# Two more experts of a token tile in full words, and the second tile's steps at other places

## The edit

Experts 4 and 5 of the first tile are taken in full words too, so six of eight are. The weight roundings (`split`) of an expert pair are asked for at steps 0, 1, 5, 6, 7, 8, 9, 10 in place of 0, 1, 1, 2, 4, 5, 5, 7, for the experts 6, 7, 0, 1, 2, 3, 4, 5 in place of 4, 5, 6, 7, 0, 1, 2, 3; steps 8 and on belong to the second tile. Of the second tile's steps qkv, `turn_a`, the projection, the second norm, and the transposes behind it are asked for one expert sooner, the others as before.

```diff
-SECOND_TILE = [0, 0, 1, 2, 2, 3, 5, 5, 5, 6, 6, 6]
+SECOND_TILE = [0, 0, 1, 1, 2, 3, 4, 4, 5, 5, 6, 6]
...
-FIRST_IN_PARTS = 4
+FIRST_IN_PARTS = 6
 
 SPLITS = list(range(FIRST_IN_PARTS, E)) + list(range(FIRST_IN_PARTS))
-SPLIT_AFTER = [0, 1, 1, 2, 4, 5, 5, 7]
+SPLIT_AFTER = [0, 1, 5, 6, 7, 8, 9, 10]
```

## What the kernel has to compute

```python
hn = layernorm(x, ln1_w, ln1_b)
qkv = hn @ in_proj_w.T + in_proj_b              # attention over the 4 batches, causal
attn = softmax(where(causal, q @ k / sqrt(16), -inf)) @ v
x1 = x + attn @ out_proj_w.T + out_proj_b
hn2 = layernorm(x1, ln2_w, ln2_b)
gates = top2(softmax(hn2 @ router_w.T))         # dense over the 8 experts, zero for the others
hmid = gelu(einsum('th,ehf->tef', hn2, w1))     # 8 experts, 256 -> 512 -> 256
y = einsum('tef,efh->th', hmid * gates, w2)
return x1 + y
```

## Baseline

| | |
|---|---|
| median of 3 runs | 326.41 us (323.06 to 327.49) |
| profiled execution | 323.61 us; span of its slowest core, core 0, 321.8 us |
| TensorE busy, 248.00 to 288.64 us (rest of the first tile) | 33.9 of 40.6 us |
| TensorE busy, 288.64 to 318.60 us (second tile) | 29.87 of 29.96 us, granted clock 1.00 |
| TensorE's granted clock, 255.40 to 261.50 us | 0.72 |
| VectorE busy, 248.00 to 288.64 and 288.64 to 318.60 us | 35.8 and 14.7 us |
| VectorE's steps from the sum of the exponentials to the weighted values (L1353 to L1360), second tile | 269.52 to 273.36 us |
| ScalarE's scale and shift of the second tile (L988) | from 255.57 us, 0.80 us |
| TensorE idle ahead of its transposes at 279.73, the router at 281.07, expert 7's transposes at 288.64 us | 0.74, 0.90, 1.54 us |

### One profiled run, no edit

The page is one execution under the profiler, slowest core; times in us unless marked ns, Lnnn a source line. Parts: engine busy times, 40 slices in busy tenths (PEclk is TensorE's granted clock), DMA queues, the critical chain, the costliest instruction groups (busy, mean ns, idle before and its releaser), DMA issues.

```text
span 321.8 us, 5704 instructions; the slowest of 8 cores (310.5 to 321.8 us)
## 1 busy us (share of the span) xinstructions
PE 271.0 (84%) x1996; PEld 204.9 (64%) x1996; DVE 192.5 (60%) x491; ACT 167.7 (52%) x339; POOL 43.0 (13%) x71
## 2 busy tenths in 40 slices
PE   7768699989487977896997869698968699779995
PEld 5536577867265765684876657566545257569995
DVE  1477556566154353746456676679684799897333
ACT  1356156645362624342785624676862778865331
POOL 1455322441102003000000000001000100000000
PEclk9798879979558997999799989999997989999999
DMA  6918999599944713300001401999000000000000
GB/s 166 311 47 167 300 247 301 143 231 279 277 100 109 200 53 98 133 0 2 0 2 45 163 2 41 334 320 339 16 2 0 4 0 0 0 2 15 4 0 16
DMA packets 26123, 35.95 MB, mean 112 GB/s; under 512 B 2800, under 2 KB 18800, under 8 KB 25968
## 3 DMA queue, kind: packets, MB, share of 16 engines
q1 hardware_dynamic: 23312, 28.52, 30.6%
q0 software_dynamic: 2048, 6.29, 7.9%
q10 hardware_dynamic: 736, 0.79, 0.9%
HBM read 27.01 MB, written 8.59 MB: 111 GB/s over the span
## 4 chain that ended last, share of the span: by engine, by line
PE 52%; DVE 26%; issue 10%; DMA 5%; ACT 3%; POOL 1%; SPq 1%; ACTq 1%; POOLq 0%; DVEq 0%
PE bank L766 8%; PE bank L779 7%; PE bank L794 6%; PE bank L787 5%; PE bank L717 5%; PE bank L903 5%; PE bank L882 3%; PE bank L810 3%; DMA biases<-in_const 3%; DVE probs L1265 3%; DVE w_low L1378 3%; PE bank L845 2%; DMA scr_rel<-rel 2%; DVE w_low L1374 2%; PE bank L888 1%
## 5 line engine op out<-in xcount | busy, mean ns | idle before, releaser
L1044 ACT ACTIVATE probs<-probs,small 128x512 f32<-128x512 f32 x64 | 45.8, 716 | 7.5 <-DVE small L1265 7.2
L794 PE MATMUL bank<-const,probs 128*128 128x128 f32 (+2 forms) x256 | 45.2, 280 | 3.8 <-ACT turned_p L932 3.1
L794 PEld LDWEIGHTS bank<-const,probs 128*128 128x128 f32 (+2 forms) x256 | 32.2, 145 | 21.0 <-issue 11.9
L932 ACT ACTIVATE turned_p<-bank 128x352 f32<-128x352 f32 (+1 forms) x58 | 30.1, 520 | 22.5 <-PE bank L794 22.2
L1265 DVE CUSTOM_DVE_ANT_0 probs<-bank,skew 128x512 f32<-128x512 f32 x32 | 20.8, 688 | 8.6 <-PE bank L717 8.4
L674 POOL DMA_DIRECT2D skew<-scr_rel x32 | 19.0, 600 | 45.9 <-DVE small L1265 32.5
L653 POOL TENSOR_SCALAR small<-small 128x1 f32<-128x1 f32 (+1 forms) x11 | 2.4, 219 | 169.1 <-DVE small L1159 169.1
L1265 DVE CUSTOM_DVE_ANT_0 probs<-bank,mask_f 128x512 f32<-128x512 f32 x32 | 21.7, 689 | 5.4 <-PE bank L717 5.1
L717 PE MATMUL bank<-keys,query 32*128 32x512 f32 x192 | 19.3, 446 | 5.0 <-ACT rel L942 2.5
L779 PE MATMUL bank<-wv_high,ctx_high 128*128 128x256 f32 x64 | 20.0, 312 | 2.8 <-DVE attended L1284 1.8
L766 PE MATMUL bank<-ctx_high,wk_high 128*128 128x512 f32 x32 | 16.7, 520 | 5.8 <-issue 5.0
(11 more groups left out here) (163 smaller groups left out, 623.1 us busy)
## 6 DMA issues: line engine op xcount, KB each, us to landing
w<-in_w SPq DMA_DIRECT2D x16, 512.0 KB, 9.4
scr_rel<-rel SPq DMA_DIRECT2D x16, 256.0 KB, 7.5
skew<-scr_rel POOLq DMA_DIRECT2D x16, 256.0 KB, 6.7
ctx<-in_ctx_T SPq DMA_DIRECT2D x4, 512.0 KB, 10.5
scr_rel<-rel SPq DMA_DIRECT2D x16, 128.0 KB, 6.5
skew<-scr_rel POOLq DMA_DIRECT2D x16, 128.0 KB, 5.5
wi<-in_L_WiT SPq DMA_DIRECT2D x8, 256.0 KB, 6.9
wo<-in_L_Wo SPq DMA_DIRECT2D x8, 256.0 KB, 7.4
```

The source lines that it names most:

```text
L794: mm = pe.transpose(to[:, at:at + size], probs[u % 6][first:P, k * P:(k + 1) * P], const[first:P, C_IDENT + first:C_IDENT + P])
L932: ins = eng.tensor_copy(to, src) if on_vector(u) else eng.activation(to, src, ACT.Copy)
L1044: act.activation(probs[u % 6][:, :], probs[u % 6][:, :], ACT.Exp, bias=bias, scale=-1.0, accum_out=acc).then_inc(exp_done, 1)
```

## Timing with the edit

The edit cost 0.89% of the run time.

The changed kernel is slower: median 329.11 us (325.79 to 336.07) against 325.20 us (322.54 to 336.30), 20 executions each. The ratio of undisturbed executions is 1.0089, 95% interval 1.0050 to 1.0128, which is 2.9 us (1.6 to 4.2).

What follows compares the result with a forecast made beforehand. It took VectorE's weight roundings to bound the first tile and gapless TensorE the second. The terms 1.3 + 0.9 + 2.2 - 2.1 = +2.3 us were cut to +1.5 for overlap, giving 327.9 us, range 323.5 to 331.5.

Steps and rivals of the forecast that it cites:

- turn_a is asked for one expert sooner: Second tile: TensorE has only 3.9 us of work ahead of turn_a, so it waits some 2.2 us for the softmax.
- The term for qkv: Second tile: its projection stands right behind its transposes, so TensorE waits about 0.9 us for ScalarE's scale and shift.
- The discount from +2.3 to +1.5 for overlap: Whole sum: some of the +2.3 us may overlap, so +1.5 was taken.
- the second tile has room: Three pairs of roundings and two of hidden values move beside the second tile, where VectorE and ScalarE have room.
- Two experts in full words: First tile: full words take 1.72 + 1.73 us an expert for 1.38 + 1.44 in parts; two experts cost 1.3 more.
- the 2.1 us forecast: Late first tile: most short TensorE waits go: 0.74, 0.90 and a third of the 1.54, about 2.1 us.
- The rival that VectorE was the true limit: First tile: all 6.7 us of TensorE's gaps close for 1.3 us more work, ending at 321.0 us; no separate chance given.

## Review

### Why the prediction was right in direction and too small

**The main cause.** The changed list asks for `turn_a`, the transposes behind the second tile's softmax, one expert before VectorE has finished that softmax. TensorE takes its steps in order, so it stood still for 2.24 us on every core. Behind the wait it worked at half its clock: on the slowest core 0.52 granted for 7 us, and the next second product in 3.62 us for 1.89. With `turn_a` and its followers alone put back, the stretch from the second tile's first transposes to the end fell from 71.2 to 66.7 us, which is the kernel before's 66.7. With the wait left in but filled by five useless matmuls, the clock stayed at 1.00 and the stretch was 68.2 us. (All three on cores whose qkv took 4.2 us, so that the clock early in the stretch is alike.) So of the 4.5 us, 3.0 are the clock and 1.5 the wait. On the other six cores the clock behind the wait cost 1.4 to 1.7 us and the wait some 1.5.

**The step that failed** is the size of the term "turn_a is asked for one expert sooner ... so it waits some 2.2 us". (Its own rows, 2.17 + 3.84 - 3.9, give 2.1.) The wait was measured at 2.24 us, but the term stopped at its end; with the clock it measured 4.5 us on the slowest core and 2.9 to 4.5 over all cores. The kernel before already showed the size of such a loss, on its core 0:

```profile
255.09 0.44 PE L745 MATMUL bank<-const,xn 128*128 128x128 f32 x2 [1.94 <-DVE xn L1172]
255.36 0.60 PE L888 MATMUL bank<-const,hidden 128*128 128x128 f32 x4
255.80 3.56 PE L882 MATMUL bank<-w,xT 128*128 128x512 f32 x4
```

After a wait of 1.94 us for the normalized tokens, the granted clock was 0.76 in the seven microseconds from 255.10, and a first product took 3.56 us for 1.88. The prediction used that stretch's clock nowhere in its sum.

The term for qkv had the same fault. It forecast a wait of 0.9 us for the scale and shift, and the wait was 0.90 us on six cores (1.47 on the two that had no wait ahead of the transposes). But qkv now stands where the first product stood, behind the wait of 1.94 us, and took 4.2 us on two cores and 5.44 on four, for 2.85 at full clock. Asking for it sooner cost 0.6 to 2.0 us.

The discount from +2.3 to +1.5 for overlap had no row behind it. Part of the wait did overlap: with the clock kept up, 2.24 us of wait cost 1.5, since later waits of TensorE changed with it: 1.17 us ahead of the router and 0.27 ahead of the projection went, and 0.74 came back ahead of expert 7's transposes. But the clock took more than that, and the whole time rose by 0.89% (0.50 to 1.28%), about 2.9 us. The range of 323.5 to 331.5 holds the 329.11 measured. That the forecast of 327.9 lies so near is in part luck: it was counted from 326.41, a median of three executions that is 1.2 us above the median of twenty.

**Also wrong: the second tile has room.** The prediction moved three pairs of roundings beside the second tile as if free, since VectorE was busy 14.7 of 30 us there. The average hid that the roundings fall on its first experts: there VectorE takes 3.4 us an expert (3.8 where the first tile's result falls in between) and TensorE 3.26. From the transposes of expert 7 to the end it took 33.8 to 34.1 us in every kernel with the spread roundings and 33.1 to 33.2 in the two with the old ones, so some 0.65 us were lost.

**What held.** Two experts in full words cost 1.72 + 1.73 us each, as forecast. In the changed kernel the waits of 0.74 us (last transposes of tokens) and 0.90 (router) went, and the 1.54 ahead of expert 7's transposes fell to 1.07: the 2.1 us forecast. The reason given, fewer roundings, covers only a part of it. With full words and spread roundings alone the 0.74 went and the 1.54 fell to 0.32, but TensorE still waited 1.17 us ahead of the router; that wait went only with the earlier `turn_a`. That side of the change works: alone it made the stretch 0.7 us shorter on half of the cores and 1.5 on the others, though the whole time's ratio, 0.9952 (0.9894 to 1.0010), doesn't clear the noise.

**The rival that VectorE was the true limit, ending at 321.0 us,** counted TensorE's gaps as the room to win. With full words and spread roundings alone, three of VectorE's seven pairs of roundings left the first tile, and expert 7's transposes came only 1.3 us earlier in the stretch, the 1.3 us of added work already paid, so 2.6 of the 6.7 us closed. What of the rest was order and what was clock wasn't parted.

**The sum from the runs,** by kinds of core, named by the time of qkv where it was asked for early. The cores of the first column came without the wait of 1.94 us to the second tile's first transposes, the others with it. Each figure is the mean of the two to six cores of that kind in one profiled execution, with the step from the row above:

| last stretch, us | qkv 2.85 us | qkv 4.2 us | qkv 5.44 us |
|---|---|---|---|
| before | 66.49 | 66.71 | 66.71 |
| full words and spread roundings | 65.01 (-1.48) | 66.05 (-0.66) | 66.05 (-0.66) |
| and qkv one expert sooner | 65.90 (+0.89) | 66.67 (+0.62) | 68.08 (+2.03) |
| and turn_a sooner, its wait filled with work | 67.35 (+1.45) | 68.19 (+1.52) | 69.66 (+1.58) |
| the change itself, wait left empty | 68.78 (+1.43) | 71.21 (+3.02) | 71.34 (+1.68) |

In the profiled execution of the changed kernel two cores were of the first kind, two of the second, the slowest among them, and four of the third. Over these eight the steps are -0.9, +1.4, +1.5 and +2.0 us, together the 4.0 us of the stretch. The prediction had 1.3 - 2.1 = -0.8 for full words and closed gaps (measured -0.9), 0.9 for qkv (1.4) and 2.2 for `turn_a` (1.5 + 2.0 = 3.5).

A busy share does not show this loss: from 273.30 to 280.30 us TensorE counted as busy for 6.53 of 7.00 us, at half speed. The Trainium skill, "Trainium Kernel Development and Optimization", section "Performance Expectations", calls matmul busy time a bad metric for how close a kernel is to roofline, because matmuls are pipelined. The trace agrees that it misleads, here because of the clock.

### What to carry to other kernels

On an engine that takes its work in order, a step moved forward is worth nothing before its inputs are ready: add up the other engines' path to that input first, and place the step behind enough independent work. Count a wait of TensorE like this one together with the work behind it at half clock, and read the granted clock beside the busy share. Work moved to an engine "with room" should be priced per step of the pipeline that it joins, not by the average of the stage.

### What the runs showed of the hardware

Behind the wait of 2.24 us (on the slowest core after 9.5 us of work at a granted clock of 1.00) work ran at half clock on all eight cores; with the same time filled by matmuls no core showed it. On the six cores that came to qkv through waits of 1.94 and 0.90 us, qkv took 4.2 or 5.44 us, on the other two 2.85. The cost behind one and the same wait differed: the same projection and second product took 1.87 + 3.41 us start to start on two cores, 1.87 + 2.3 on two others, and 1.2 to 1.5 + 2.9 to 3.2 on the rest, at waits alike within 0.01 us. So the clock's share of a wait's cost is known only within a range (1.4 to 3.0 us here, against the kernel with the wait filled), and the same program's last stretch was 68.8 us on one core and 71.4 on another. When the clock falls against the work isn't set by the program, as far as these traces show.
